# A decoder layer on one core: wide attention blocks open with two score steps in a row, then both steps' transposes

## The chip, the cores and the metric

The kernel runs on one core of a Trainium2 chip. The metric is the device time of one execution in microseconds; 480.23 us is the median of three runs before the change (479.43 to 480.69). A core has five engines that run side by side, each in the order of its own instruction stream, and that wait for each other by semaphores: TensorE (PE, with its weight loads listed as PEld), VectorE (DVE), ScalarE (ACT), GpSimd (POOL) and SyncE (SP), which issues the DMAs.

## The reference

The input x is 4 sequences of 512 tokens with 128 features. Three residual sublayers follow each other:

```python
x = x + attn(layernorm(x))        # causal self-attention with a relative-position bias
x = x + xattn(layernorm(x), ctx)  # cross-attention over 77 context rows
x = x + ffn(layernorm(x))         # 8 experts, 2 chosen per token, plus a shared one
```

The change touches the self-attention. Per sequence and head (16 heads of width 8):

```python
scores = einsum('bhid,bhjd->bhij', q, k)
bias = take_along_axis(einsum('bhid,pd->bhip', q, rel_key), clip(j - i + p - 1, 0, p - 1))
attn = softmax(where(j <= i, (scores + bias) * scale, -inf))
out = einsum('bhij,bhjd->bhid', attn, v).reshape(b, s, e) @ Wo + bo
```

All arithmetic is fp32.

## The kernel before

**Blocks and steps.** The 512 queries of a sequence are cut into 4 tiles of 128. The kernel takes them in the order 2, 1, 3, 0 (`ORDER`, L252), sequence after sequence, so there are 16 blocks, numbered g = 0 to 15. Since attention is causal, tiles 2 and 3 have many keys and tiles 1 and 0 few; the blocks with even g (tiles 2 and 3) are the wide ones. A block has 8 steps, u = 0 to 7, of 16 queries each (times 8 heads per half, so 128 rows in each of two halves). A step s = 8g + u goes through this chain:

1. `scores(s)` on TensorE (L1497): 16 matmuls for q times k (L1516) and 16 for the bias and mask (L1526), into one of two pairs of PSUM banks. It waits until ScalarE has read the pair's previous content, that is until the exponentials of step s - 2 are done.
2. `maxima(s)` on VectorE (L1123, instruction L1127): the negated row maximum.
3. `exponentials(s)` on ScalarE (L699, L710): two activations, into a ring of 4 slots.
4. `transpose_weights(s)` on TensorE (L1531, L1545): 128x128 transposes into one of two banks of psT, two to a key tile.
5. `copy_units(s)` on VectorE (L1078, L1091), for some banks of wide blocks on ScalarE (L660, L673): out of psT into the SBUF tiles from which `attend_block` (L1549, L1483) makes the weighted sum over the values in the next block.

**Order of the streams.** The order is written out by hand in one loop over the steps for each engine; there is no scheduler. TensorE issues `scores(s)` and then `transpose_weights(s - 2)`, so that a step's maxima and exponentials run beside other work; VectorE issues `maxima(s)` and then `copy_units(s - 2)`. In narrow blocks (tiles 1 and 0) the steps 2 and 3, and 4 and 5, already go in pairs (`in_pair`, L263): both scores, then both transposes, with one reduction for both maxima (L1134).

**Pieces between the steps.** The preparation of the cross-attention is cut into small pieces that TensorE issues after a step's work, all in one bank of the tensor psOM: key pieces (L1593, block 4), token pieces (`tokens_piece`, L1596, instruction L1601; among others at step 1 of blocks 6, 10 and 14), query pieces (L1609), head pieces (L1617), and "early probes" (`early_probe`, L1649, `x_probe_half`, L1630, instruction L1626). A probe is 8 matmuls (listed so with fp32 in two parts) that fill both psOM banks; VectorE reads them with `x_max_half` (L1104, instruction L1110), issued at the end of the same step. The list `EARLY_PROBES` (L348) has probes at steps (10, 0), (12, 0), (12, 1) and (14, 0) of wide blocks. A next probe waits until the one before is read (L1636), and a piece waits until every probe listed ahead of its step is read:

```python
for f, i in pieces_of(g, u):
    ...
    pe.wait_ge(x_probe_read, probes_until(g, u))     # L1692
```

VectorE also has, at step 0 of a block, `add_y` (L1069, L1073), and at step 2 `spread_sums` (L1094, L1097 and L1098).

Of the kernel before, what the change touches and what calls it, by code (L numbers as in the profile page):

```python
# [28 lines left out]
TB = S // T  # L29
# [31 lines left out]
def build(nc, x, ctx_in, pack_a, pack_b, rel_base, out):  # L61
# [6 lines left out]
    with ExitStack() as stack:  # L68
# [183 lines left out]
        ORDER = [TB - 2, 1, TB - 1, 0]  # L252
# [10 lines left out]
        def in_pair(g, u):  # L263

            return ORDER[g % TB] < 2 and 2 <= u <= 5
# [19 lines left out]
        def bank_at(s):  # L287


            g, u = divmod(s, BS)  # L290
            return 2 * (fill_of[s] % 2), 256 * (u % 2) if in_pair(g, u) else 0

        def units(blk):


            return [list(range(j, min(j + 2, blk + 1))) for j in range(0, blk + 1, 2)]
# [40 lines left out]
        def tile_of(g):  # L337

            return g // TB * TB + ORDER[g % TB]
# [518 lines left out]
        def _(dve):  # L858
# [235 lines left out]
            def spread_sums(g):  # L1094

                dve.wait_ge(scores_read, PRO + (g + 1) * BS)
                c.link(v.reciprocal(row_inv[:], row_sum[:, g % 2, :]))  # L1097
                v.tensor_tensor(spread2[:].rearrange("p r (u i) -> p r u i", i=QG),  # L1098
                                row_inv[:].rearrange("p (u r) -> p r u", r=2).unsqueeze(3)
                                .to_broadcast([128, 2, BS, QG]),  # L1100
                                ca["row_query"].unsqueeze(1).unsqueeze(1).to_broadcast([128, 2, BS, QG]),
                                ALU.mult).then_inc(spread_ready, 1)
# [36 lines left out]
            for s in range(ALL_STEPS):  # L1139
                g, u = divmod(s, BS)  # L1140
                if g and u == 2:
                    spread_sums(g - 1)
                if g and u == BS - 2:
                    finish(g - 1)
                if g == 2 and u == 0:
                    dve.wait_ge(bias_added, B)
                if g > 1 and u == 0:
                    add_y(g - 2, tile_of(g - 2))
                if not in_pair(g, u):
                    maxima(s)  # L1150
                    if s >= 2:
                        copy_units(s - 2)
                elif u % 2 == 0:
                    maxima_of_pair(s)
                    copy_units(s - 2)
                    copy_units(s - 1)
                if s == KEYS_AT:
                    dve.wait_ge(ctx_k_copied, 1)
                    head_centre(ctx_k[:], xc_flat[0:M], sq_flat[0:M], stat[0:M], M, TB * H)
                if s == KEYS_SCALED:  # L1160
                    dve.wait_ge(x_max_cleared, 2)
                    head_scale(xc_flat[0:M], stat[0:M], M, TB * H, B)

                b, n = divmod(g, TB)
                f = b - 1
                if f >= 0 and n == 1 and u == 0:
                    dve.wait_ge(y_added, (f + 1) * TB + ONE)
                    ln_mean(f)
                if f >= 0 and n == 1 and u == 1:
                    ln_subtract(f)  # L1170
                if f >= 0 and n == 1 and u == 2:
                    ln_square()
                if f >= 0 and n == 1 and u == 3:
                    ln_sum()
                if f >= 0 and n == 1 and u == 5:
                    refine(stat, TB, B + 1 + 2 * f)
                    ln_multiply()
                if f >= 0 and n == 2 and u == 4:
                    dve.wait_ge(piece_read, piece_at(f, 3) + 1)
                    head_mean(stage_flat, stat, TB * H)  # L1180
                if f >= 0 and n == 2 and u == 5:
                    head_subtract(stage_flat, xc_flat, stat, 128, TB * H)
                if f >= 0 and n == 2 and u == 6:
                    head_square(xc_flat, sq_flat)
                if f >= 0 and n == 2 and u == 7:
                    head_sum(sq_flat, stat, TB * H)
                if f >= 1 and n == 0 and u == 4:
                    refine(stat, TB * H, B + 2 * f)
                if f >= 1 and n == 0 and u == 5:

                    dve.wait_ge(piece_ready, piece_at(f - 1, 0))
                    head_multiply(xc_flat, stat, 128)

                if (g, u) in EARLY_PROBES:
                    x_max_half(*divmod(EARLY_PROBES.index((g, u)), 2 * TB), psOM)
                if (g, u) == EARLY_SHIFT:
                    x_shift(0, psO)
# [221 lines left out]
        def _(pe):  # L1419
# [240 lines left out]

            for s in range(ALL_STEPS):
                g, u = divmod(s, BS)
                if not in_pair(g, u):
                    scores(s)
                    if s >= 2:
                        transpose_weights(s - 2)
                    if g and 2 <= u <= 5:
                        attend_block(g - 1, u - 2)
                elif u % 2 == 0:
                    scores(s)  # L1670
                    scores(s + 1)
                    transpose_weights(s - 2)
                    transpose_weights(s - 1)
                else:

                    attend_block(g - 1, u - 3)
                    attend_block(g - 1, u - 2)
                b, n = divmod(g, TB)
                f = b - 1
                if g == TB and u in KEY_STEPS:  # L1680
                    key_piece(KEY_STEPS.index(u), g)
                if (g, u) in EARLY_PROBES:
                    early_probe(g, u)
                if (g, u) == EARLY_SHIFT:
                    pe.wait_ge(psO_read, PRO + g)
                    x_shift_of(0, psO)
                for f, i in pieces_of(g, u):
                    if u > 4:
                        pe.wait_ge(rec_copied, g)
                    else:  # L1690
                        pe.wait_ge(y_added, g - 1 + ONE)
                    pe.wait_ge(x_probe_read, probes_until(g, u))  # L1692
                    if i < 2:
                        tokens_piece(f, i)
                    elif i < 4:
                        queries_piece(f, i - 2)
                    else:
                        heads_piece(f, i - 4)
                if g and u == 4:
                    pe.wait_ge(piece_read, pieces_until(g, u))  # L1700
                    pe.wait_ge(x_probe_read, probes_until(g, u))
                    sum_rows(g - 1)
                if g and u == 7:
                    pe.wait_ge(piece_read, pieces_until(g, u))
                    pe.wait_ge(x_probe_read, probes_until(g, u))
                    project_o(g - 1, cb["wo"])
# [317 lines left out]
```

## Time and profile before

| | |
|---|---|
| median of 3 runs | 480.23 us |
| profiled execution | 476.53 us, its span 474.7 us |
| mean granted TensorE clock in it | 0.986 |
| PE busy | 436.1 us, 92% of the span |
| DVE busy | 328.7 us, 69% |
| ACT busy | 267.0 us, 56% |
| POOL busy | 161.7 us, 34% |
| the chain that ended last | PE 69%, DVE 17%, ACT 4% |

Busy time is the time that an engine's instructions take, the span runs from the first instruction to the last. The 1.8 us between the span and the time of the profiled execution lie around the instructions. A row of the timeline gives start and length in us, engine, source line, operation, tile written and tiles read, the count, and in brackets the idle time before it with what ended it. Neighbouring instructions overlap a little: what one costs in a row is read from its start to the start of the next.

### The profile page before, as it was taken

To read this page: it belongs to the slowest core of one execution; us is meant where nothing else is said; L and a number is where in the kernel's file an instruction comes from. 1 tells how busy PE (TensorE), PEld (TensorE's weight loads), DVE (VectorE), ACT (ScalarE), POOL (GpSimd) and SP (SyncE) were. 2 spreads that over 40 slices of the span, in tenths; PEclk is the share of its full clock that TensorE was granted. 3 is DMA by queue.
4 is the path that set the end of the run, shared out by engine and by line. 5 is a ranking of instruction groups with operands and counts; after the bars stand their busy time and mean duration, and the time that the engine had idled before them with its cause. 6 is when DMAs were issued, how large, how long until landed. Compare 5 with 4: busy or idle time off the path is not lost.

```text
span 474.7 us, 17238 instructions
## 1 busy us (share of the span) xinstructions
PE 436.1 (92%) x7304; PEld 276.5 (58%) x7304; DVE 328.7 (69%) x672; ACT 267.0 (56%) x815; POOL 161.7 (34%) x95
## 2 busy tenths in 40 slices
PE   1989999999998999999799999998878989999996
PEld 1655655756654756655565665574435434767765
DVE  4747886568878478877757986867676696566633
ACT  5547466566566466555435645645543556746653
POOL 6389482224423835240951340093300000000000
PEclk9999999999999899999799999999998999999999
DMA  8131000100000000000000000000000004412351
GB/s 275 70 117 28 27 8 19 28 23 19 12 23 3 25 26 11 18 25 3 23 4 25 4 3 3 1 5 1 1 1 1 1 0 179 169 33 80 123 184 40
DMA packets 17465, 19.49 MB, mean 41 GB/s; under 512 B 1659, under 2 KB 14575, under 8 KB 17263
## 3 DMA queue, kind: packets, MB, share of 16 engines
q1 hardware_dynamic: 17391, 18.41, 11.7%
q8 instruction: 58, 0.95, 0.8%
q14 instruction: 16, 0.13, 0.1%
HBM read 16.17 MB, written 2.16 MB: 39 GB/s over the span
## 4 chain that ended last, share of the span: by engine, by line
PE 69%; DVE 17%; ACT 4%; issue 4%; DMA 3%; SPq 2%; POOL 1%; DVEq 0%; ACTq 0%; POOLq 0%
PE psT L1545 15%; PE psS L1516 13%; PE psS L1526 8%; PE psOM L1483 7%; PE psT L1915 5%; PE psS L1898 5%; DVE neg_max L1127 2%; DVE x_max L1110 2%; ACT prob L710 2%; PE psOM L1626 2%; PE psT L1626 2%; DVE pt_even L1091 2%; PE psS L1745 2%; PE psOM L1772 1%; PE psOM L1573 1%
## 5 line engine op out<-in xcount | busy, mean ns | idle before, releaser
L710 ACT ACTIVATE prob<-psS,neg_max 128x208 f32<-128x208 f32 (+23 forms) x256 | 120.9, 480 | 70.6 <-DVE neg_max L1127 39.7
L1127 DVE TENSOR_REDUCE neg_max<-psS 128x2 f32<-128x672 f32 (+9 forms) x96 | 77.0, 802 | 42.6 <-PE psS L1526 41.9
L475 POOL TENSOR_TENSOR stat<-stat,pack_a_sb 128x4 f32<-128x4 f32 (+2 forms) x16 | 54.2, 3390 | 152.2 <-DVE stat L930 112.9
L1545 PE MATMUL psT<-pack_a_sb,prob 128*128 128x128 f32 (+4 forms) x640 | 96.0, 286 | 6.6 <-DVE pt_even L1091 3.7
L1545 PEld LDWEIGHTS psT<-pack_a_sb,prob 128*128 128x128 f32 (+4 forms) x640 | 65.9, 133 | 45.8 <-issue 27.0
L1516 PE MATMUL psS<-k_v,q_both 64*32 64x336 f32 (+23 forms) x2048 | 88.8, 402 | 2.6 <-ACT prob L710 1.7
L1526 PE MATMUL psS<-rel_shifted,q_both 36*32 36x268 f32 (+16 forms) x2048 | 72.4, 339 | 0.0
L509 POOL TENSOR_TENSOR q_both<-qT,pack_a_sb 128x1024 f32<-128x1024 f32 x16 | 31.7, 1982 | 80.5 <-PE psS L1526 78.4
L1526 PEld LDWEIGHTS psS<-rel_shifted,q_both 36*32 36x32 f32 x2048 | 37.9, 109 | 24.5 <-issue 17.5
L710 ACT ACTIVATION_READ_ACCUMULATOR prob<-psS,neg_max 128x1 f32 x256 | 50.9, 199 | 0.0
L1091 DVE COPY pt_even<-psT 128x512 f32<-128x512 f32 x64 | 43.7, 682 | 2.9 <-PE psT L1545 2.7
L1915 PEld LDWEIGHTS psT<-pack_b_sb,prob 128*128 128x128 f32 x288 | 36.5, 192 | 14.9 <-issue 9.2
L515 POOL TENSOR_TENSOR q_both<-q_rep,pack_a_sb 128x1024 f32<-128x1024 f32 x16 | 41.1, 2569 | 2.2 <-DMA q_rep<-q_scratch 2.2
L767 ACT ACTIVATE prob<-psS 77x2048 f32<-77x2048 f32 x16 | 29.9, 1872 | 20.1 <-PE psS L1745 20.1
L1915 PE MATMUL psT<-pack_b_sb,prob 128*128 128x128 f32 x288 | 38.1, 276 | 1.8 <-DVE prob L1373 1.8
L1516 PEld LDWEIGHTS psS<-k_v,q_both 64*32 64x32 f32 x2048 | 26.1, 106 | 22.3 <-issue 15.4
L673 ACT ACTIVATE pt_diag<-psT 80x256 f32<-80x256 f32 (+2 forms) x64 | 23.9, 374 | 22.3 <-PE psT L1545 22.3
L1898 PE MATMUL psS<-qT,pack_b_sb 128*128 128x512 f32 x72 | 36.4, 594 | 0.0
L822 ACT ACTIVATE prob<-psS 128x512 f32<-128x512 f32 x36 | 21.5, 597 | 25.6 <-PE psS L1898 25.6
L673 ACT ACTIVATE pt_even<-psT 128x256 f32<-128x256 f32 x32 | 12.3, 383 | 33.1 <-PE psT L1545 33.1
L1091 DVE COPY pt_diag<-psT 80x256 f32<-80x256 f32 (+2 forms) x64 | 25.7, 410 | 0.6 <-PE psT L1545 0.5
L1483 PE MATMUL psOM<-pt_diag,V_now 128*32 128x128 f32 x512 | 25.5, 275 | 0.0
(180 smaller groups left out, 600.5 us busy)
## 6 DMA issues: line engine op xcount, KB each, us to landing
q_rep<-q_scratch SPq DMA_DIRECT2D x128, 32.0 KB
k_v<-w_scratch SPq DMA_DIRECT2D x8, 512.0 KB, 5.5
q_both<-w_scratch SPq DMA_DIRECT2D x8, 512.0 KB, 5.4
pack_b_sb<-pack_b_dram SPq DMA_DIRECT2D x1, 1641.5 KB, 9.4
X<-x_dram SPq DMA_DIRECT2D x4, 256.0 KB, 5.4
q_scratch<-qT SPq DMA_DIRECT2D x4, 256.0 KB, 2.2
out_dram<-X SPq DMA_DIRECT2D x4, 256.0 KB, 2.9
pack_a_sb<-pack_a_dram SPq DMA_DIRECT2D x1, 535.0 KB, 4.7
```

The lines of the kernel that those rows point to most:

```text
L475: nc.gpsimd.tensor_tensor(st[:, 5, 0:groups], st[:, 2, 0:groups], ca["root"][0:parts, 0:groups], ALU.pow).then_inc(seeded, 1)
L515: nc.gpsimd.tensor_tensor(q_rel[:, slot].rearrange("p (g i) h -> p g i h", i=QT), q_rep[:, slot].rearrange("p h (g i) -> p g i h", i=QT), ...
L673: ins = nc.scalar.activation(dst, src, ACT.Copy)
L710: ins = nc.scalar.activation(prob[:, s % 4, half, 0:wide], psS[:, bank + half, at:at + wide], ACT.Exp, bias=neg_max[:, s % 4, half:half + ...
L1091: ins = v.tensor_copy(dst, src)
L1127: v.tensor_reduce(neg_max[:, s % 4], psS[:, bank:bank + 2, 0:read_width(*divmod(s, BS))], AX_X, ALU.max, negate=True).then_inc(max_ready, 1)
L1483: ins = mm(psO[quadrant * 32:quadrant * 32 + 32, 0:T], val, w, start=(i == 0 and n == 0), stop=(i == HQ - 1 and n == len(mine[0]) - 1))
L1516: mm(psS[32 * c:32 * c + 32, bank + half, at:at + wide], q_blk[rows, g % 2, q0:q0 + QT, :].rearrange("p i h -> p (i h)"), kT[rows, b * S:b ...
L1526: ins = mm(psS[32 * c:32 * c + 32, bank + half, at + lo:at + wide], q_rel[rows, g % 2, q0:q0 + QT, :].rearrange("p i h -> p (i h)"), rel[r ...
L1545: ins = nc.tensor.transpose(psT[0:w, k % 2, at:at + T], prob[:, s % 4, half, j * T:j * T + w], ident)
L1898: mm(psS[:, k % 4, :], cb["w1"][:, e * D:e * D + D], xn_of[b], start=True, stop=True).then_inc(h_ready, 1)
L1915: ins = mm(psT[:, b % 2, t * D:t * D + D], hidden[:, k % 3, t * T:t * T + T], cb["w2"][:, e * D:e * D + D], start=(i == 0 and t == 0), sto ...
```

## The change

A new predicate names steps 0 and 1 of every wide block but the first (blocks 2, 4, 6, 8, 10, 12 and 14). At step 0 of those, TensorE issues the scores of steps 0 and 1, then the transposes of the two last steps of the narrow block before; VectorE issues both maxima, then both copies. Step 1's turn then issues only what follows the attention work in the loop: the pieces and probes of that step. ScalarE's stream and the waits themselves are as before.

```diff
@@ -289,6 +289,11 @@
+        def opening(g, u):
+            return g > 0 and ORDER[g % TB] >= 2 and u < 2
@@ -1146,7 +1151,13 @@
                 if g > 1 and u == 0:
                     add_y(g - 2, tile_of(g - 2))
-                if not in_pair(g, u):
+                if opening(g, u):
+                    if u == 0:
+                        maxima(s)
+                        maxima(s + 1)
+                        copy_units(s - 2)
+                        copy_units(s - 1)
+                elif not in_pair(g, u):
                     maxima(s)
                     if s >= 2:
                         copy_units(s - 2)
@@ -1660,7 +1671,13 @@
             for s in range(ALL_STEPS):
                 g, u = divmod(s, BS)
-                if not in_pair(g, u):
+                if opening(g, u):
+                    if u == 0:
+                        scores(s)
+                        scores(s + 1)
+                        transpose_weights(s - 2)
+                        transpose_weights(s - 1)
+                elif not in_pair(g, u):
                     scores(s)
                     if s >= 2:
                         transpose_weights(s - 2)
```

Lines below the new function stand 5 lower in the changed kernel on VectorE and 11 lower on TensorE.

TensorE at the opening of block 10, before, from the first transposes on: L1545 are transposes, L1626 the probe of step 0, L1516 and L1526 the scores (32x416 those of step 1, 32x464 those of step 2), L1601 the token piece of step 1.

```order
L1545 MATMUL psT<-pack_a_sb,prob 128x128 x2
L1545 MATMUL psT<-pack_a_sb,prob 112x128 x2
L1626 MATMUL psOM<-x_key,x_qT 128x154 x4
L1516 MATMUL psS<-k_v,q_both 32x416 x8
L1526 MATMUL psS<-rel_shifted,q_both 32x272 x2
L1526 MATMUL psS<-rel_shifted,q_both 32x268 x2
L1526 MATMUL psS<-rel_shifted,q_both 32x264 x2
L1526 MATMUL psS<-rel_shifted,q_both 32x260 x2
L1545 MATMUL psT<-pack_a_sb,prob 128x128 x4
L1601 MATMUL psOM<-pack_a_sb,stage 128x128 x2
L1516 MATMUL psS<-k_v,q_both 32x464 x8
```

The same stretch of TensorE now, with the lines' new numbers (L1527 and L1537 the scores, L1556 the transposes, L1637 the probe, L1612 the token piece):

```order
L1527 MATMUL psS<-k_v,q_both 32x416 x8
L1537 MATMUL psS<-rel_shifted,q_both 32x272 x2
L1537 MATMUL psS<-rel_shifted,q_both 32x268 x2
L1537 MATMUL psS<-rel_shifted,q_both 32x264 x2
L1537 MATMUL psS<-rel_shifted,q_both 32x260 x2
L1556 MATMUL psT<-pack_a_sb,prob 128x128 x2
L1556 MATMUL psT<-pack_a_sb,prob 112x128 x2
L1556 MATMUL psT<-pack_a_sb,prob 128x128 x4
L1637 MATMUL psOM<-x_key,x_qT 128x154 x4
L1612 MATMUL psOM<-pack_a_sb,stage 128x128 x2
L1527 MATMUL psS<-k_v,q_both 32x464 x8
```

The second scores moved ahead of the first transposes and of the probe, and the token piece now follows directly on the probe. In block 12 the probe of step 1 takes the piece's place.

VectorE at the opening of block 10, before: L1127 are the maxima, L1091 the copies, L1110 the read of the probe.

```order
L1127 TENSOR_REDUCE neg_max<-psS 128x2
L1091 COPY pt_odd<-psT 128x16x16
L1091 COPY pt_diag<-psT 112x16x16
L1110 TENSOR_REDUCE x_max<-psOM 128x2x4
L1127 TENSOR_REDUCE neg_max<-psS 128x2
L1091 COPY pt_odd<-psT 128x16x16
L1091 COPY pt_diag<-psT 128x16x16
L1097 RECIPROCAL row_inv<-row_sum 128x16
```

The same stretch of VectorE now (L1132 the maxima, L1096 the copies, L1115 the read of the probe):

```order
L1132 TENSOR_REDUCE neg_max<-psS 128x2 x2
L1096 COPY pt_odd<-psT 128x16x16
L1096 COPY pt_diag<-psT 112x16x16
L1096 COPY pt_odd<-psT 128x16x16
L1096 COPY pt_diag<-psT 128x16x16
L1115 TENSOR_REDUCE x_max<-psOM 128x2x4
L1102 RECIPROCAL row_inv<-row_sum 128x16
```

The read of the probe moved behind the second maxima and behind the copies of both steps.

## Rows read from the trace of the kernel before

**Rows 1.** Timeline of PE, opening of block 10 (start us, us, engine, line, operation).

```profile
202.61 0.66 PE L1545 MATMUL psT<-pack_a_sb,prob 128*128 128x128 f32 x4
203.20 0.80 PE L1626 MATMUL psOM<-x_key,x_qT 32*128 32x154 f32 x8
203.93 0.93 PE L1516 MATMUL psS<-k_v,q_both 64*32 64x416 f32 x16
...
205.23 0.66 PE L1545 MATMUL psT<-pack_a_sb,prob 128*128 128x128 f32 x4
205.72 0.38 PE L1601 MATMUL psOM<-pack_a_sb,stage 128*128 128x128 f32 x2
206.03 1.01 PE L1516 MATMUL psS<-k_v,q_both 64*32 64x464 f32 x16
```

**Rows 2.** Windows, rest of block 10: length, then busy us of PE, PEld, DVE, ACT, POOL; PEclk; DMA.

```profile
206.03:225.28 19.25, 19.25 (x326) 11.27 (x326) 13.75 (x22) 11.83 (x38) 2.13 (x2) 1.00 0.06 17
```

**Rows 3.** Timeline of DVE, opening of block 10.

```profile
202.81 0.99 DVE L1127 TENSOR_REDUCE neg_max<-psS 128x2 f32<-128x800 f32 x1 [0.55 <-PE psS L1526]
203.72 0.41 DVE L1091 COPY pt_odd<-psT 128x256 f32<-128x256 f32 x1
...
204.38 0.79 DVE L1110 TENSOR_REDUCE x_max<-psOM 128x8 f32<-128x616 f32 x1
205.43 1.02 DVE L1127 TENSOR_REDUCE neg_max<-psS 128x2 f32<-128x832 f32 x1 [0.26 <-PE psS L1526]
```

**Rows 4.** Chain of waits in time order, block 5, steps 2 and 3 (a pair).

```profile
119.10 0.54 PE psS L1516 x16
...
120.02 0.38 PE psS L1516 x16
...
120.78 1.02 PE psT L1545 x8
```

**Rows 5.** Timeline of ACT, block 10: the last instruction of the narrow block's exponentials.

```profile
202.26 0.20 ACT L710 ACTIVATION_READ_ACCUMULATOR prob<-psS,neg_max 128x1 f32 x1
```

**Rows 6.** Timeline of PE and then of DVE, block 13, steps 0 and 1.

```profile
268.73 0.41 PE L1617 MATMUL psOM<-pack_a_sb,spaced 128*128 128x128 f32 x2 [0.73 <-issue]
...
267.83 0.80 DVE L1110 TENSOR_REDUCE x_max<-psOM 128x8 f32<-128x616 f32 x1
```

**Rows 7.** Timeline of PE and of DVE, opening of block 14.

```profile
283.66 0.66 PE L1545 MATMUL psT<-pack_a_sb,prob 128*128 128x128 f32 x4
...
287.08 1.01 PE L1516 MATMUL psS<-k_v,q_both 64*32 64x464 f32 x16
...
283.92 0.98 DVE L1127 TENSOR_REDUCE neg_max<-psS 128x2 f32<-128x800 f32 x1
```

**Rows 8.** Timeline of PE and of DVE, opening of block 12.

```profile
246.46 0.43 PE L1545 MATMUL psT<-pack_a_sb,prob 128*112 128x128 f32 x2
...
247.55 0.72 PE L1516 MATMUL psS<-k_v,q_both 64*32 64x288 f32 x16
...
249.73 0.80 PE L1516 MATMUL psS<-k_v,q_both 64*32 64x336 f32 x16
...
248.84 0.76 DVE L1127 TENSOR_REDUCE neg_max<-psS 128x2 f32<-128x576 f32 x1 [0.36 <-PE psS L1526]
249.51 0.42 DVE L1091 COPY pt_diag<-psT 128x256 f32<-128x256 f32 x1
249.86 0.80 DVE L1110 TENSOR_REDUCE x_max<-psOM 128x8 f32<-128x616 f32 x1
```

**Rows 9.** Timeline of PE, block 8, the scores of step 2.

```profile
169.81 0.80 PE L1516 MATMUL psS<-k_v,q_both 64*32 64x336 f32 x16 [0.16 <-ACT prob L710]
```

**Rows 10.** Windows around the ends of blocks 6, 10 and 14, columns as in rows 2.

```profile
154.00:160.00 6.00, 4.81 (x112) 3.78 (x116) 3.63 (x10) 3.06 (x18) 5.95 (x1) 0.72 0.16 46
228.00:240.00 12.00, 10.36 (x256) 8.22 (x256) 6.62 (x14) 3.62 (x20) 11.59 (x2) 0.72 0.09 25
...
306.00:309.00 3.00, 2.08 (x49) 1.67 (x47) 2.82 (x7) 2.12 (x7) 0.43 (x1) 1.00 0.00 0
```

## The prediction on record

> **What bounds the kernel now.** I read the page's busy shares first: PE is busy 92% of the span and no other engine over 69%, and the chain that ended last is mostly PE. Then the PE timeline at the openings that the change rewrites, then what DVE and ACT do beside them. The reader is to see in [rows 1] that at the opening of block 10 one PE row follows on the other from 202.61 to 206.03 without an idle time in brackets, and in [rows 2] that PE is busy 19.25 of the next 19.25 us while DVE works only 13.75. So here every microsecond added to or taken from PE's stream shows in the end, and DVE has room, but only if what PE waits for is not queued late on it. The question is therefore twofold: what PE saves by the new order, and which of its waits on DVE or ACT comes to bind.
>
> **What the new order saves on PE.** Start to start, 16 score matmuls of one width take 0.54 us behind other work and 0.38 behind scores [rows 4]: changing over to scores costs 0.16. Eight transposes in a row take 1.02 us there, four alone 0.59 (202.61 to 203.20, [rows 1]): joining two groups of four saves 2 x 0.59 - 1.02 = 0.16. An opening drops one change of each kind, so up to 0.32 us for wide groups of transposes, and seven openings together at most 2.2 us.
>
> The Trainium skill says of this (TensorEngine Tiling (Array Packing), Key Properties) that changing the tiling mode, and not only the tile, drains TensorE; scores are issued as 64-row by 32-column tiles and transposes as full ones, and the trace agrees with its 0.16. By that rule alone the change would be a pure gain of the 2.2 us above.
>
> **Where that saving can go.** Step 2's scores may start only when step 0's exponentials are done, and these hang on the end of step 0's scores, which does not move. At block 8 PE already waits 0.16 us for exactly that [rows 9]. There a saving between the two points only lengthens the wait: zero. The openings without a probe are blocks 2, 4, 6 and 8. Their worth lies between 0 and 4 x 0.32 = 1.3 us; I take 0.1, near the lower end, because the one row that shows the wait is of this kind. The second scores now start one group of transposes earlier and need the exponentials of the narrow block's last step: these end at 202.46 [rows 5], and the scores would start at 202.61. That is 0.15 us to spare, so I price this wait at 0 (if it did bind, by some tenths at one opening).
>
> **What it adds: a wait that had cover.** A piece of step 1 waits until the probe of step 0 has been read, and so does a probe of step 1. Before, the second scores and transposes stood between the two, some 1.8 us of PE work (203.93 to 205.72), and DVE read the probe at once, at 204.38 [rows 3]. Now probe and piece are neighbours, and the read stands on DVE behind two maxima and four copies. Both changes push the same way.
>
> Block 10, in us of this trace. Step 0's scores end at 202.61. The second ones took 203.93 to 205.23, 1.30; without the changeover 1.14, so to 203.75. Both groups of transposes, 1.02, to 204.77. The probe, 0.73 (203.20 to 203.93), to 205.50. The piece could start there. On DVE the first maxima end at 203.72. The second start 0.20 after their scores (205.43 against 205.23), at 203.95; they take 0.94 (1.02 less the 0.08 by which the next starts early, as 0.91 from 202.81 to 203.72 against 0.99), to 204.89. Four copies at 0.33 (two from 203.72 to 204.38), to 206.21. The read, 0.79, to 207.00. How soon PE follows is seen in block 13, where a head piece stands behind a probe: the read ends at 268.63, the piece starts at 268.73, after 0.73 us idle that the trace calls issue [rows 6]. So the piece starts at 207.10, step 2's scores 0.31 later (205.72 to 206.03) at 207.41, against 206.03: **1.38 us later**, and PE idles 1.6 us.
>
> Block 14 has the same widths, probe and piece. Scores end at 283.66, the first maxima run from 283.92 to 284.83, the second from 285.00 (283.66 + 1.14 + 0.20) to 285.94, copies to 287.26, the read to 288.05, the piece at 288.15, step 2 at 288.46 against 287.08 [rows 7]: **1.38 us**.
>
> Block 12 has two probes and a narrow block of one key tile before it. Scores end at 246.46. The second took 247.55 to 248.64 (the maxima's 248.84 less 0.20), 1.09, now 0.93, to 247.39. Maxima from 247.59, 0.67 long (248.84 to 249.51), to 248.26; two copies at 0.35 to 248.96; the read of 0.80 to 249.76. The second probe starts at 249.86 and takes 0.73; step 2 at 250.59 against 249.73 [rows 8]: **0.86 us**.
>
> The terms: 1.38 + 1.38 + 0.86 = 3.62, less 0.1, is 3.5 us on the profiled execution's 476.53 us, which gives 480.0 us by its own measure. Around its span of 474.7 us lie 1.8 us that do not change. The median of the runs is 3.7 us above that execution; I add the 3.5 to the median: **483.7 us**. The stalls are bounded on both sides: from 0 (if the read came in time, then the 0.32 of rows 4 is gained instead) to the whole delay of the read. What is queued behind the waiting piece is step 2's scores and so everything later on PE; DVE and ACT then wait for PE. I see no place that gives the delay back: the 19.25 us behind it are all PE's [rows 2], and all that DVE does there starts from PE's results.
>
> **The rivals.**
>
> *The clock falls too.* The granted clock went to half (1.2 of 2.4 GHz) twice, after PE had been idle in parts of a block's end: over 6 us it was 0.72 on average, over 12 us again 0.72 [rows 10]. At half clock PE does half the work, so these cost 6 x 0.28 = 1.7 and 12 x 0.28 = 3.4 us. The new idle of 1.6 us is longer than the 0.92 us (3.00 less 2.08) at the end of block 14, behind which the clock stayed at 1.00, and nearly that of the second fall (12.00 less 10.36, 1.64, and more ahead of it). Against: those falls had sparse work on both sides, and here PE is full before and after. One fall gives 485.4 to 487.1.
>
> The Trainium skill (TensorE: Matmul & The Clock Gate, PE-mode transpose) holds that transposes do not count as PE activity for the clock. The new order puts all transposes right ahead of the idle time, so by that rule a fall would be likely and 485.4 to 487.1 the answer. The trace speaks against it: the 3 us at the end of block 14 are idle and transposes for the most part, and show 1.00.
>
> *The delay is given back.* PE waits on other things at the ends of blocks 10 and 14; if one of these does not move with PE (POOL or a DMA), up to the 1.2 to 1.6 us of that idle time is regained, for 481.0 to 482.5. For: such idle exists [rows 10]. Against: VectorE, on which it waits, is itself fed by PE.
>
> *Not slower.* The read comes before PE gets to the piece, and the saved changeovers are all that is left: 480.2 - 2.2 = 478.0 at best. It decides from the point at which the read ends by 205.5 in block 10, 1.5 us ahead of my sum; DVE would have to start the second maxima before their scores exist. Only if the exponentials of step 0, not the piece, held step 2 could less than this do. The price of the saving may also be larger than rows 4 show.
>
> **How the numbers follow.** Three stalls as summed, 62%, own range 482.6 to 484.8. A fall of the clock on top, 15%. Given back in part, 13%. Not slower, 10%. The time is that of the first. The range takes in the first two and the upper part of the third: 481.4 to 487.0. What a measurement can tell from no change is 0.3%, 1.4 us. Slower than 481.7 are the first two and a third of the third, 0.81; the rest of the third and four tenths of the last are no change, 0.13; faster 0.06.
>
> **What would show it.** PE at block 10 and 14: scores, scores, eight transposes, probe, then 1.6 us idle ahead of the token piece, put down to DVE's read or to issue; block 12: 1.1 us ahead of the second probe. DVE: the read ends 4.4 us after the end of step 0's scores (207.00 against 202.61; before 2.6), and the opening of blocks 2, 4, 6 and 8 as long as it was. The saving is right if the second scores start to start are 0.16 shorter. It is wrong if the token piece starts right behind the probe, if step 2's scores are held by ACT in block 10, if the plain openings become shorter by 0.3 us each, or if the granted clock is below 1.00 behind a stall.

## The result, and the profile after

The changed kernel takes 484.51 us (median of 4 runs, 483.72 to 485.41) against 479.83 us for the kernel before in the same measurement: a ratio of 1.0122, 95% interval 1.0092 to 1.0152. The forecast was slower, 483.7 us within 481.4 to 487.0; it came 4.7 us slower where 3.5 were forecast. A second measurement, with other executions, gave 484.93 against 478.90 us, a ratio of 1.0129 (1.0097 to 1.0161).

| | before | after |
|---|---|---|
| span of the profiled execution | 474.7 us | 483.2 us |
| its mean granted TensorE clock | 0.986 | 0.972 |
| PE busy | 436.1 us | 441.8 us |
| DVE busy | 328.7 us | 329.5 us |
| token pieces on PE, idle time ahead of them | 0.1 us | 3.2 us |

The two spans lie 8.5 us apart, more than the medians do. That is chance of the one execution, as will be seen: the kernel before, traced again, had a span of 481.9 us.

PE at the opening of block 10, from the changed kernel's timeline; it answers to [rows 1]:

```profile
201.64 0.90 PE L1527 MATMUL psS<-k_v,q_both 64*32 64x400 f32 x16
202.34 0.65 PE L1537 MATMUL psS<-rel_shifted,q_both 36*32 36x272 f32 x16
202.81 0.93 PE L1527 MATMUL psS<-k_v,q_both 64*32 64x416 f32 x16
203.53 0.65 PE L1537 MATMUL psS<-rel_shifted,q_both 36*32 36x272 f32 x16
204.11 1.09 PE L1556 MATMUL psT<-pack_a_sb,prob 128*128 128x128 f32 x8
205.13 0.80 PE L1637 MATMUL psOM<-x_key,x_qT 32*128 32x154 f32 x8
207.46 0.41 PE L1612 MATMUL psOM<-pack_a_sb,stage 128*128 128x128 f32 x2 [1.53 <-issue]
207.80 1.67 PE L1527 MATMUL psS<-k_v,q_both 64*32 64x464 f32 x16
```

DVE over the same time, answering to [rows 3]:

```profile
203.11 0.99 DVE L1132 TENSOR_REDUCE neg_max<-psS 128x2 f32<-128x800 f32 x1 [0.55 <-PE psS L1537]
204.31 1.02 DVE L1132 TENSOR_REDUCE neg_max<-psS 128x2 f32<-128x832 f32 x1 [0.20 <-PE psS L1537]
205.25 0.41 DVE L1096 COPY pt_odd<-psT 128x256 f32<-128x256 f32 x1
...
206.57 0.79 DVE L1115 TENSOR_REDUCE x_max<-psOM 128x8 f32<-128x616 f32 x1
```

The probe is written by 205.93 (its end in the row), but DVE reads it from 206.57 only, behind both maxima and four copies; the read ends at 207.36, and 0.10 us later the token piece goes, after 1.53 us in which PE does nothing. The trace puts this down to issue, as in [rows 6]; that it is the read shows in the times. The last row of PE tells a second thing: the same matmuls of step 2 have 1.67 us where they had 1.01 [rows 1], because the clock has fallen.

The blocks are best compared one by one. A window runs here from one `project_o` (the last piece of a block's step 7) to the next; the columns are as in [rows 2], the first number being the length and the 1.00 behind the POOL column the granted clock. Blocks 10, 12, 14 and the rest of the program, before:

```profile
201.02:225.28 24.26, 24.26 (x411) 14.06 (x410) 17.95 (x30) 14.11 (x46) 7.14 (x4) 1.00 0.05 14
245.01:263.80 18.79, 18.79 (x352) 10.40 (x352) 14.32 (x27) 10.81 (x39) 6.28 (x7) 1.00 0.06 17
282.07:306.32 24.25, 24.25 (x410) 14.05 (x409) 18.53 (x30) 14.09 (x46) 3.81 (x2) 1.00 0.01 3
327.02:474.70 147.68, 132.96 (x930) 82.66 (x926) 92.98 (x208) 80.69 (x114) 10.24 (x13) 0.99 0.18 65
```

The same in the changed kernel's trace:

```profile
201.32:228.67 27.35, 25.82 (x410) 14.79 (x409) 18.08 (x30) 14.19 (x46) 7.12 (x4) 0.94 0.04 12
248.48:268.15 19.67, 18.56 (x353) 10.54 (x353) 14.33 (x27) 10.76 (x39) 6.29 (x7) 1.00 0.06 16
286.39:313.71 27.32, 25.77 (x411) 14.88 (x410) 18.62 (x30) 14.09 (x46) 3.81 (x2) 0.94 0.01 2
334.63:483.00 148.37, 135.94 (x930) 83.84 (x926) 92.98 (x208) 80.69 (x114) 10.23 (x13) 0.97 0.20 65
```

Block 12 is 0.88 us longer, all of it idle PE (19.67 less 18.56 is 1.11 idle, less what PE saves). Blocks 10 and 14 are 3.09 and 3.07 us longer, of which 1.5 is idle and 27.35 x 0.06 = 1.6 is the clock. All other blocks keep their length within 0.25 us; block 6 is 0.15 us shorter.

The changed kernel was measured and traced a second time, after the other experiments:

> The changed kernel once more, for more executions and a second trace. Theory: blocks 10, 12 and 14 again 1.4, 0.9 and 1.4 us longer by their idle time, and 1.7 us more for each behind whose idle time the clock falls in this execution; median +4.5 to +5.1 us; of that about 3.7 us at an equal mean clock, the rest by a lower mean clock (0.975 against 0.981). Rival (the first trace's two falls were chance): no fall behind the stalls here, +3.5 us.

Blocks 10, 12 and 14 in that trace:

```profile
200.72:226.43 25.71, 24.18 (x410) 14.07 (x409) 18.05 (x30) 14.19 (x46) 7.11 (x4) 1.00 0.05 13
246.22:267.44 21.22, 20.11 (x353) 11.11 (x353) 14.43 (x27) 10.75 (x39) 6.29 (x7) 0.92 0.05 15
285.70:311.39 25.69, 24.14 (x410) 14.14 (x409) 18.60 (x30) 14.08 (x46) 3.81 (x2) 1.00 0.01 3
```

The idle times are the same, but the clock now stayed at 1.00 in blocks 10 and 14, which are 1.45 and 1.44 us longer than before, and fell in block 12. Of the other blocks only block 7 moved by more than 0.06 us; it is 0.94 us shorter than before, at a granted clock of 1.00 instead of 0.90. So the stalls are the same in both traces, and whether a fall follows is a matter of the execution.

### The profile page after: what moved, and what is told of

Same layout as the page of the kernel before. It is cut to its first block, busy times and chain, and to the rows that moved or that the text cites. A ratio compares the mean times of both kernels' runs of the same rounds, so it can differ in the third digit from the quotient of the medians.

```text
span 483.2 us, 17238 instructions
## 1 busy us (share of the span) xinstructions
PE 441.8 (91%) x7304; PEld 280.2 (58%) x7304; DVE 329.5 (68%) x672; ACT 266.9 (55%) x815; POOL 161.8 (33%) x95
## 3 DMA queue, kind: packets, MB, share of 16 engines
q1 hardware_dynamic: 17391, 18.41, 12.1%
## 4 chain that ended last, share of the span: by engine, by line
PE 70%; DVE 16%; issue 5%; ACT 5%; DMA 3%; POOL 1%; SPq 0%; DVEq 0%; ACTq 0%; POOLq 0%
PE psT L1556 14%; PE psS L1527 13%; PE psS L1537 8%; PE psOM L1494 8%; PE psT L1932 5%; PE psS L1915 5%; DVE neg_max L1132 3%; ACT prob L715 2%; PE psT L1637 2%; DVE x_max L1115 2%; PE psS L1762 2%; PE psOM L1789 2%; PE psOM L1637 2%; DVE pt_even L1096 2%; PE psOM L1584 1%
## 5 line engine op out<-in xcount | busy, mean ns | idle before, releaser
L1132 DVE TENSOR_REDUCE neg_max<-psS 128x2 f32<-128x672 f32 (+9 forms) x96 | 76.9, 801 | 47.6 <-PE psS L1537 46.8
L1556 PE MATMUL psT<-pack_a_sb,prob 128*128 128x128 f32 (+4 forms) x640 | 94.2, 285 | 6.6 <-DVE pt_even L1096 3.5
L1527 PE MATMUL psS<-k_v,q_both 64*32 64x336 f32 (+23 forms) x2048 | 89.6, 405 | 3.1 <-ACT prob L715 2.6
L1556 PEld LDWEIGHTS psT<-pack_a_sb,prob 128*128 128x128 f32 (+4 forms) x640 | 66.0, 133 | 43.9 <-issue 27.4
L1537 PE MATMUL psS<-rel_shifted,q_both 36*32 36x268 f32 (+16 forms) x2048 | 73.4, 343 | 0.0
L1537 PEld LDWEIGHTS psS<-rel_shifted,q_both 36*32 36x32 f32 x2048 | 38.1, 109 | 25.3 <-issue 18.3
L1096 DVE COPY pt_even<-psT 128x512 f32<-128x512 f32 x64 | 43.6, 682 | 2.3 <-PE psT L1556 2.1
L1527 PEld LDWEIGHTS psS<-k_v,q_both 64*32 64x32 f32 x2048 | 26.4, 105 | 23.5 <-issue 14.2
L678 ACT ACTIVATE pt_even<-psT 128x256 f32<-128x256 f32 x32 | 12.3, 383 | 39.0 <-PE psT L1556 39.0
L1494 PE MATMUL psOM<-pt_even,V_now 128*32 128x128 f32 x640 | 25.9, 292 | 0.0
```

Source lines behind the costliest of these rows:

```text
L678: ins = nc.scalar.activation(dst, src, ACT.Copy)
L1096: ins = v.tensor_copy(dst, src)
L1132: v.tensor_reduce(neg_max[:, s % 4], psS[:, bank:bank + 2, 0:read_width(*divmod(s, BS))], AX_X, ALU.max, negate=True).then_inc(max_ready, 1)
L1494: ins = mm(psO[quadrant * 32:quadrant * 32 + 32, 0:T], val, w, start=(i == 0 and n == 0), stop=(i == HQ - 1 and n == len(mine[0]) - 1))
L1527: mm(psS[32 * c:32 * c + 32, bank + half, at:at + wide], q_blk[rows, g % 2, q0:q0 + QT, :].rearrange("p i h -> p (i h)"), kT[rows, b * S:b ...
L1537: ins = mm(psS[32 * c:32 * c + 32, bank + half, at + lo:at + wide], q_rel[rows, g % 2, q0:q0 + QT, :].rearrange("p i h -> p (i h)"), rel[r ...
```

## The experiments

Each was timed beside the kernel before on the same chip. Since the clock differs from one execution to the next, one more number is used: a least-squares fit over all 174 executions listed with a clock of this study, in which every kernel has a level of its own in each measurement and the time rises with the clock lost in the execution, (1 - mean clock) x span. The slope came out as 0.61 us per us lost, the scatter around it as 0.6 us. The level tells what a kernel costs at an equal clock; the differences in the last column have standard errors of 0.2 to 0.4 us. The kernel before has its level at 473.0 to 473.4 us in three measurements and loses 8.9 to 9.3 us of clock. (In the first measurement its clock is not listed; the row of the changed kernel there is set against the 473.2 of the next one.) The slope is an average over falls in full and in sparse stretches. Behind a stall, where PE is full, a fall cost more: in block 10 of the changed kernel 3.09 less 1.45, which is 1.64 us, for the 1.6 us of clock lost in it.

| run | median, us | before, us | ratio (95% interval) | clock lost, us | at equal clock, us |
|---|---|---|---|---|---|
| the changed kernel, first measurement | 484.51 | 479.83 | 1.0122 (1.0092-1.0152) | 12.3 | +3.8 |
| the changed kernel, again | 484.93 | 478.90 | 1.0129 (1.0097-1.0161) | 12.6 | +4.0 |
| the kernel before, again | 478.84 | 478.90 | 0.9993 (0.9977-1.0009) | 9.8 | +0.1 |
| openings without a probe | 478.31 | 479.02 | 0.9991 (0.9969-1.0012) | 9.0 | -0.2 |
| openings with a probe | 484.20 | 479.02 | 1.0102 (1.0068-1.0135) | 11.5 | +3.7 |
| pieces behind step 2's scores | 479.86 | 479.02 | 1.0016 (0.9999-1.0033) | 10.1 | +0.3 |
| stall filled with work | 484.42 | 479.02 | 1.0118 (1.0083-1.0152) | 12.6 | +3.6 |
| TensorE's order only | 483.91 | 478.75 | 1.0107 (1.0065-1.0150) | 11.7 | +4.1 |
| VectorE's order only | 496.54 | 478.75 | 1.0324 (1.0268-1.0379) | 18.3 | +11.0 |
| read ahead of the copies | 484.23 | 478.75 | 1.0100 (1.0066-1.0134) | 12.6 | +2.7 |
| probe and read first | 477.77 | 478.75 | 0.9986 (0.9965-1.0006) | 8.0 | 0.0 |
| before, with the fill | 485.09 | 478.90 | 1.0131 (1.0111-1.0150) | 12.1 | +4.7 |
| candidate | 478.17 | 478.90 | 0.9996 (0.9967-1.0026) | 10.7 | -0.8 |

### Which openings cost

```diff
-            return g > 0 and ORDER[g % TB] >= 2 and u < 2
+            return g in (2, 4, 6, 8) and u < 2
```

> The new order at blocks 2, 4, 6 and 8 only, whose openings have no probe. Theory (the loss comes from the wait for the probe's read): block 6 gets 0.15 us shorter as in the changed kernel, the others stay within 0.05, and the whole is within 0.5 us of the kernel before; no granted-clock fall at an opening. Rival (the order itself costs, for instance because step 0's copies come late on DVE): about 4/7 of the measured 4.7 us, so +2.7 us. Rival (saved changeovers pay in full): -1.3 us.

Measured: no difference that can be told, -0.2 us at equal clock. In its trace block 6 is 0.15 us shorter and blocks 2, 4 and 8 have their old length within 0.02. Where the saving goes in those shows in the changed kernel's trace, at step 2's scores of block 8, where PE waits 0.46 us for the exponentials instead of 0.16 [rows 9]; in blocks 2 and 4 such a wait of 0.21 and 0.32 us is new, and in block 6 there is none:

```profile
170.12 0.80 PE L1527 MATMUL psS<-k_v,q_both 64*32 64x336 f32 x16 [0.46 <-ACT prob L715]
```

The opposite half:

```diff
+            return g in (10, 12, 14) and u < 2
```

> The new order at blocks 10, 12 and 14 only. Theory: all of the loss is here: +4.7 us in the median as in the changed kernel, with PE idle 1.5, 1.1 and 1.5 us ahead of the token piece, the second probe and the token piece; each stall costs 1.4, 0.9 and 1.4 us itself and 1.7 us more where the granted clock falls behind it. Rival (the order itself costs): +2.0 us.

Measured: +5.2 us in the median and +3.7 at equal clock; blocks 10, 12 and 14 are 3.09, 0.88 and 3.07 us longer, to 0.01 us as in the changed kernel, with the falls again behind the stalls of 10 and 14. At equal clock the whole loss sits in the three openings with a probe, and without a probe the new order costs nothing.

### Giving the cover back

```diff
                 elif not in_pair(g, u):
-                    scores(s)
+                    if not (u == 2 and opening(g, 0)):
+                        scores(s)
...
+                if opening(g, u) and u == 1:
+                    scores(s + 1)          # ahead of step 1's pieces and probes
```

> As the changed kernel, but in all seven openings what TensorE issues at the end of step 1 (token piece, key piece, second probe) comes behind the scores of step 2 instead of ahead of them. Theory: the read of the probe ends at about 207.1 in block 10's time while the scores of step 2 run until 207.0, so the wait is covered but for 0.1 us, no idle time over 0.3 us, no clock fall at blocks 10 and 14, and the kernel is back at the time of before or up to 1 us under it (saved changeovers: 0.3 us at blocks 10 and 14, less at 12). Rival (the loss comes from DVE being late with the copies, not from the probe's read): still +3 us or more, with the idle time now ahead of the transposes of step 0.

Measured: +0.3 us at equal clock, 3.6 us better than the changed kernel. PE at block 10 in its trace:

```profile
205.26 1.09 PE L1556 MATMUL psT<-pack_a_sb,prob 128*128 128x128 f32 x8
206.28 0.80 PE L1637 MATMUL psOM<-x_key,x_qT 32*128 32x154 f32 x8
207.01 1.01 PE L1527 MATMUL psS<-k_v,q_both 64*32 64x464 f32 x16
207.82 0.70 PE L1537 MATMUL psS<-rel_shifted,q_both 36*32 36x304 f32 x16
208.61 0.41 PE L1612 MATMUL psOM<-pack_a_sb,stage 128*128 128x128 f32 x2
```

Step 2's scores follow on the probe at once, and the read ends beside them. The gain over before is only 0.12 and 0.14 us in blocks 10 and 14 instead of the 0.3 expected. Block 12 is 0.38 us longer, for the second probe's read now holds up another user of the same banks: PE waits 0.20 us for x_max ahead of the attention matmuls. Block 6, whose token piece the edit moved too, is 0.08 us longer instead of 0.15 shorter. So the cause is confirmed (the missing cover), the size of the saving is not.

### Filling the stall

```diff
+                if u == 1 and g in (10, 12, 14):
+                    fill(s + 1, 2)   # the 16 q-k matmuls of step 2, twice, into step 2's banks
```

> As the changed kernel, but TensorE fills the stall: ahead of the waiting piece of blocks 10, 12 and 14 the 16 q-k products of step 2 are issued twice more (into the banks that step 2's scores then overwrite), 1.6 to 1.8 us of work. Theory (the idle time makes the clock fall): idle time gone, the granted clock stays at 1.00 at blocks 10 and 14, each of these blocks is 1.4 to 1.7 us longer than before instead of 3.1, block 12 about 1.1; in the profile some 3 us less than the changed kernel up to block 15, in the median about 1 to 2 us less. Rival (the falls come from the eight transposes in a row, or by chance): blocks 10 and 14 still 3.1 us longer.

Measured: 484.42 us, as slow as the changed kernel. The trace, blocks 10, 11, 12, 14 and the rest:

```profile
201.29:227.16 25.87, 25.87 (x443) 14.57 (x441) 18.08 (x30) 14.21 (x46) 7.14 (x4) 1.00 0.05 13
227.16:248.45 21.29, 18.63 (x444) 14.19 (x443) 12.10 (x24) 8.13 (x39) 14.54 (x4) 0.76 0.06 15
248.45:268.23 19.78, 19.78 (x384) 10.99 (x384) 14.33 (x27) 10.78 (x39) 6.30 (x7) 1.00 0.06 16
286.50:312.31 25.81, 25.81 (x443) 14.63 (x441) 18.60 (x30) 14.11 (x46) 3.80 (x2) 1.00 0.01 2
333.50:483.00 149.50, 135.53 (x930) 83.97 (x926) 93.06 (x208) 80.80 (x114) 10.25 (x13) 0.97 0.20 65
```

In blocks 10, 12 and 14 nearly all came as the theory has it: no idle time (length and PE busy are equal), clock 1.00, 1.61, 0.99 and 1.56 us longer than before. But the forecast for the median failed: the executions lose 12.6 us of clock as those of the changed kernel do. So what is not lost behind the stalls is lost elsewhere. Where, this trace doesn't tell: its block 11 is at 0.76 and 1.6 us longer than in the first trace of before, but the second trace of before has the same without any change (below). So idle time at the openings cannot be all of it. The control for that is the same fill in the kernel before, where it is a pure delay by work:

> The kernel before with the 16 q-k products of step 2 issued twice more ahead of the pieces of step 1 in blocks 10, 12 and 14: 1.6, 1.3 and 1.6 us of TensorE work, no idle time anywhere new. It tells what a pure delay of the later stages does to the clock. Theory A (the clock is lost only behind new idle time): mean clock as before, 0.981, time +4.4 us. Theory B (any delay shifts the later, sparse stages against the moments at which the clock is set, and costs clock there): mean clock near 0.974 as in the filled kernel, time +5.5 to +6 us.

Measured: blocks 10, 12 and 14 are 1.86, 1.30 and 1.87 us longer without idle time, at clock 1.00; the kernel takes +6.2 us in the median, +4.7 at equal clock, and loses 12.1 us of clock instead of 9.3. Theory A doesn't fit, and the number of theory B came nearly right, with only 4 executions, which lost 11.1 to 12.6 us each: a delay of 5.0 us in all, 1.9 of it ahead of block 11, went with more loss of clock though PE was not idle in it. That the shift of the later stages is the reason, as theory B has it, is not shown.

### Which half of the order

TensorE's new order with VectorE's old one:

> TensorE's new order, VectorE's old one (maxima, copy, read of the probe, maxima, copy). Theory (the cost is what stands between the end of the probe and the end of its read, and nothing else): the read now starts as soon as the probe is written, so at block 10 PE idles about 1.0 us instead of 1.5 and the block costs 0.8 us instead of 1.4; block 14 the same, block 12 about 0.8; together +2.3 us without any fall of the clock, and 1.7 us more for each fall. Rival (late maxima of step 1 hurt): over +3 us, with PE waiting for ACT at the scores of step 3.

Measured: block 10 has 0.96 us of idle time and is 0.89 us longer, block 14 0.84, as expected. Block 12 is 3.89 longer, with a mean clock of 0.85 in it, behind 1.00 us of idle time. The rival was wrong about the scores of step 3, which follow without a wait in block 10, but block 2 brought something nobody expected: it is 1.10 us longer (below). With it the kernel is at +4.1 us at equal clock instead of the 2.3 forecast. VectorE's new order with TensorE's old one:

> VectorE's new order, TensorE's old one (scores, transposes, probe, scores, transposes, piece). Theory: the read of the probe now waits behind the maxima of step 1, whose scores come after the probe, and behind all copies: in block 10 it ends at about 208.5 of the old time, the piece stalls 2.8 us and the block costs 2.9 us; block 14 the same, block 12 2.1: +7.8 us, with a fall of the clock behind each stall up to +13 us. Rival (only TensorE's order matters, since it took the cover away): about 0.

Measured: +17.8 us in the median, where +13 was expected at most, and +11.0 at equal clock instead of 7.8, beside a loss of 18.3 us of clock. Blocks 2 and 3 are 1.10 and 0.65 us longer, which nobody forecast. PE at block 10, in the slowest of the four executions (498.66 us):

```profile
206.35 0.80 PE L1637 MATMUL psOM<-x_key,x_qT 32*128 32x154 f32 x8
207.08 0.93 PE L1527 MATMUL psS<-k_v,q_both 64*32 64x416 f32 x16
207.80 0.65 PE L1537 MATMUL psS<-rel_shifted,q_both 36*32 36x272 f32 x16
208.38 0.66 PE L1556 MATMUL psT<-pack_a_sb,prob 128*128 128x128 f32 x4
211.74 0.66 PE L1612 MATMUL psOM<-pack_a_sb,stage 128*128 128x128 f32 x2 [2.70 <-issue]
```

The stall is 2.70 us where 2.8 were expected, although TensorE's cover is whole here; with the clock at half behind it, block 10 is 5.69 us longer. Each half alone makes a stall; TensorE's takes the cover away, VectorE's puts the read late, and the second is the dearer one.

### Moving the read and the probe

VectorE reads the probe ahead of the copies:

```diff
                         maxima(s + 1)
+                        if (g, u) in EARLY_PROBES:
+                            x_max_half(*divmod(EARLY_PROBES.index((g, u)), 2 * TB), psOM)
                         copy_units(s - 2)
```

> As the changed kernel, but VectorE reads the probe of step 0 ahead of the four copies: maxima, maxima, read, copies. Theory: the read ends 1.0 us after the probe; blocks 10 and 14 cost 0.8 us each and block 12 0.7, together +2.2 us less 0.15 for block 6; if the clock falls only behind idle time as long as 1.5 us, it does not fall here, and the median is about +2.1 us. Rival (copies are what PE needs next): the gain at the piece is lost again at the transposes of step 0, and the kernel is as slow as the changed one.

Measured: blocks 10 and 14 are 0.89 and 0.85 us longer (0.8 expected) with 0.96 us idle, at equal clock the kernel is at +2.7. The sum of the blocks was right, the median was not (+5.5): the clock falls behind a stall of this length too, in this trace behind the 1.00 us of idle time in block 12, which is 2.26 us longer. Then TensorE issues the probe ahead of the transposes as well:

```diff
                         scores(s + 1)
+                        if (g, u) in EARLY_PROBES:
+                            early_probe(g, u)
                         transpose_weights(s - 2)
```

> As the run with the read ahead of the copies, and TensorE also issues the probe of step 0 right behind the two scores, ahead of the eight (block 12: four) transposes. Theory: the transposes cover the read; PE idles 0.25 us ahead of the piece in blocks 10 and 14 and 0.5 us in block 12; these blocks cost 0.1, 0.1 and 0.2 us, the whole is within 0.5 us of the kernel before, and the clock does not fall at the openings. Rival (both scores in a row are bad in themselves): still over +2 us.

Measured: no difference from before, 0.0 at equal clock. PE and DVE at block 10:

```profile
204.15 0.80 PE L1639 MATMUL psOM<-x_key,x_qT 32*128 32x154 f32 x8
204.88 1.09 PE L1558 MATMUL psT<-pack_a_sb,prob 128*128 128x128 f32 x8
206.17 0.41 PE L1614 MATMUL psOM<-pack_a_sb,stage 128*128 128x128 f32 x2 [0.20 <-issue]
...
205.28 0.79 DVE L1115 TENSOR_REDUCE x_max<-psOM 128x8 f32<-128x616 f32 x1
```

The eight transposes run beside the read, and 0.20 us of idle time is left. Blocks 10, 12 and 14 are 0.13, 0.21 and 0.11 us longer than before, as forecast. Both scores, both transposes and both maxima still go in pairs; only the probe and its read moved.

### A candidate

> Candidate: the new order at blocks 2, 6, 10 and 14 only; at 10 and 14 the probe right behind the two scores, its read ahead of the copies, and the token piece behind the scores of step 2; blocks 4, 8 and 12 as before. Theory: block 6 gains 0.15, blocks 10 and 14 some 0.2 us each, block 12 is as before, no idle time over 0.2 us at the openings; -0.5 us in all, which is below what a measurement can tell: 0.0 to -1.0 us. Rival (the saved changeovers cannot be had): 0.0 and blocks 10 and 14 unchanged in length.

Measured: blocks 6, 10 and 14 are 0.14, 0.25 and 0.31 us shorter than before, block 12 is as it was, at equal clock -0.8 us; the ratio of 0.9996 (0.9967 to 1.0026) cannot tell it from no change. The blocks (0.70 us together) and the level (its standard error is 0.2) agree on a small gain as it was forecast, but these 12 executions lost 10.7 us of clock against 9.3, and in the median nothing here beats the kernel before.

### The kernel before against itself

> The kernel before against itself, as a measure of chance: ratio 1.000 within its interval, every block's length within 0.05 us of the first trace except where the clock falls at the ends of blocks 6 and 10 and in the last stages, which is expected to differ by 1.7 us or a multiple.

Measured: 0.9993, and all blocks within 0.02 us but block 7 (0.16 shorter) and block 11 (1.55 longer, and as much in four traces of the experiments). Yet its trace, of the very same program, is 7.2 us longer than the first one. Block 11 and the rest:

```profile
225.50:246.78 21.28, 18.63 (x444) 14.12 (x443) 12.09 (x24) 8.11 (x39) 14.53 (x4) 0.76 0.05 15
328.78:481.80 153.02, 140.27 (x930) 85.98 (x926) 93.06 (x208) 80.85 (x114) 10.23 (x13) 0.93 0.18 63
```

The rest takes 153.02 us at 0.93 instead of 147.68 at 0.99, so the clock moves a single execution more than the whole change does. It also means that a fall in block 11 or in the rest, seen in one trace, can't be put down to a change.

## Why the prediction was right, and where it was not

**The stalls.** Forecast were 1.38, 0.86 and 1.38 us for blocks 10, 12 and 14; the traces have 1.45, 0.88 and 1.44 where the clock stayed up. The mechanism, its places, the read's end on DVE (0.79 us long, PE following 0.10 later) and the idle time (1.6 forecast, 1.53 measured; 1.1 and 1.11 in block 12) are as worked out. The runs with half the openings and those that move the read show that nothing else in the order costs. The absolute time came within 0.8 us in part by chance, for the kernel before was itself 0.4 us faster in this measurement than the 480.23 us that the sum started from; the difference was missed by 1.2 us.

**The saved changeovers.** The term of 0.16 us for changing to scores, from [rows 4], was mis-sized for wide blocks. Both scores of block 10 took 2.57 us before (201.34 to 202.61 and 203.93 to 205.23) and 2.47 after (201.64 to 204.11): 0.10. The prediction's own sign fails here: the second scores take 1.30 us from start to start as before, and the first ones, which now have scores behind them, are 0.10 shorter. The 0.06 us missing, and 0.34 instead of 0.31 us from the piece to step 2's scores, cover the 0.06 to 0.07 by which blocks 10 and 14 came out longer than forecast. The 0.16 for joining the transposes was too high for block 10 as well: the second group, with a full-size token piece behind it, took only 0.49 us before (205.23 to 205.72, [rows 1]), so 0.59 + 0.49 - 1.02 = 0.06 was to be had; the path to the piece doesn't use that term. The candidate, in which nothing waits, gets 0.25 to 0.31 us from an opening, near the 0.32 of the upper bound, but by another order, in which the token piece has moved too. The plain openings gave 0.15 in all against 0.1 forecast, held by the exponentials as [rows 9] suggested and the waits of 0.21 to 0.46 us show.

**No giving back.** The 3.6 us showed in full in the blocks (1.45 + 0.88 + 1.44, less 0.15 for block 6) and at equal clock (+3.8 and +4.0), so this rival is out. So is the one on the other side: the read did not come in time.

**The clock.** This is the step that failed. The likeliest case took the stalls without it and gave the falls 15%, and a granted clock below 1.00 behind a stall was the prediction's own sign of being wrong; it showed. In the changed kernel's two traces three of six stalls have a fall of 1.6 us behind them, in the trace of the probed openings two of three, and on average over its measured executions the changed kernel loses 12.3 to 12.6 us of clock against 9.3. At 0.61 us each these 3 us are worth 1.9 us on average, which with the 3.8 to 4.0 at equal clock makes 5.7 to 5.9, beside the 4.7 and 6.0 measured. Some 2.6 of the 3 us fit the falls behind the stalls (three of 1.7 us in two traces), but such a count rests on two executions. The reasoning compared the new idle time with the longest one that [rows 10] showed without a fall, 0.92 us, and took the full PE on both sides as protection. (By the windows used here the stretches of [rows 10] lie in the narrow blocks 7, 11 and 15, behind the ends of blocks 6, 10 and 14.) The full PE did not protect. Stalls of 1.1 and 1.0 us had a fall behind them (block 12 in the second trace, and in the runs with TensorE's order only and with the read ahead of the copies), and stalls of 1.5 had none (blocks 10 and 14 in the second trace), so the length does not decide alone.

**Two rules against the traces.** That changing the tiling mode drains TensorE (the Trainium skill, TensorEngine Tiling (Array Packing), Key Properties) agrees with the 0.10 and 0.16 us. The rule that transposes do not count as activity for the clock (the Trainium skill, TensorE: Matmul & The Clock Gate, PE-mode transpose) would make a fall likelier the more transposes stand ahead of the idle time. The runs don't bear that out: blocks 10 and 14, with eight transposes, kept the clock at 1.00 in the second trace, and block 12, with four, lost it. Nor is it a clean test, for the probe, 0.73 us of other matmuls, stands between transposes and idle time, which the prediction passed over.

**What stays open.** New idle time is not needed for losing more clock: the kernel before with added work lost 12.1 us, in its trace all of it outside blocks 10, 12 and 14, which ran at 1.00. Why a program that is delayed by 4 to 5 us from block 10 on loses 3 us more of clock, no run here settles. That the sparse stretches then fall differently on whatever the clock goes by would fit, but it is only argued. How much of the changed kernel's loss comes from its idle time and how much from the delay is open too.

## What to carry to other kernels

A wait that costs nothing may be covered by work that stands between its two ends in the order; before moving that work, list every wait that spans it, also those of side tasks that share a PSUM bank, and place the read first on the engine that serves it. When two engines' orders are changed together, work out each half alone too: here each half alone made the stall, and taking the probe and its read out of the pairs removed it. Where a saving is under 1 us, compare the lengths of single blocks in the traces and the time at equal clock, for here the granted clock alone moved an execution by several us.

## What the runs showed of the hardware

**A small VectorE instruction that took four times as long beside GpSimd.** In block 2 of the run with TensorE's order only, from the timelines of DVE, POOL and PE:

```profile
65.28 1.85 DVE L1103 TENSOR_TENSOR spread<-row_inv,pack_a_sb 128x256 f32<-128x256 f32 x1
...
64.89 1.96 POOL L514 TENSOR_TENSOR q_both<-qT,pack_a_sb 128x1024 f32<-128x1024 f32 x1
...
68.92 1.06 PE L1550 MATMUL psT<-pack_a_sb,prob 128*128 128x128 f32 x8 [1.06 <-DVE pt_even L1096]
```

And in the changed kernel:

```profile
65.06 0.43 DVE L1103 TENSOR_TENSOR spread<-row_inv,pack_a_sb 128x256 f32<-128x256 f32 x1
...
65.17 2.14 POOL L514 TENSOR_TENSOR q_both<-qT,pack_a_sb 128x1024 f32<-128x1024 f32 x1
```

The same instruction takes 0.43 us when it starts 0.11 us ahead of GpSimd's and 1.85 when it starts 0.39 behind, ending 0.28 us after GpSimd's does; the copy behind it came late, and PE waited 1.06 us. That is the 1.10 us of block 2, in the run with VectorE's order only as well. In the kernel before, too, it starts 0.10 us ahead and takes 0.42. Here a shift of half a microsecond between the two engines cost a whole one. The Trainium skill (Advanced Engine Details and Errata, GPSIMD Details) says that GpSimd shares a read and a write interface with VectorE and conflicts with its instructions that have two SBUF inputs; this one reads row_inv and a constant, and the trace agrees with 1.85 against 0.43 us.

**The clock between equal executions.** One program, two traces: spans of 474.7 and 481.9 us, mean clocks of 0.986 and 0.965.
